# Two score matmuls of 64 stationary columns in place of one of 128, in the third of four attention layers

**Trace summary.** How to read it: one execution, slowest core, us unless ns; L and a number is a source line. 1 busy time by engine, 2 the same in 40 slices (tenths; PEclk the granted TensorE clock), 3 DMA queues, 4 the chain that set the end, 5 groups by cost and what they waited for, 6 DMA issues and landing times.

```text
span 2035.9 us, 31344 instructions
## 1 busy us (share of the span) xinstructions
PE 1965.3 (97%) x11694; PEld 1656.5 (81%) x11694; DVE 1441.9 (71%) x2823; ACT 780.0 (38%) x1583; POOL 590.6 (29%) x388
## 2 busy tenths in 40 slices
PE   7797899999999999999999999899999999999999
PEld 2133799999868888888888887799989899999987
DVE  6998577777856767667676676576767666676785
ACT  2241533433443344444444442443333334333332
POOL 4895411110032232232232214231222223122212
PEclk9999999999979999999999999999999999999999
DMA  4102100100020010111011001010100101010001
GB/s 143 43 0 47 52 28 19 34 28 3 2 70 27 30 50 27 35 45 31 30 45 37 21 8 57 24 38 23 37 27 27 37 24 37 24 37 27 27 1 42
DMA packets 29637, 68.36 MB, mean 34 GB/s; under 512 B 6128, under 2 KB 7280, under 8 KB 29488
## 3 DMA queue, kind: packets, MB, share of 16 engines
q1 hardware_dynamic: 28016, 63.74, 10.4%
q10 hardware_dynamic: 1472, 2.62, 0.4%
HBM read 59.99 MB, written 2.10 MB: 30 GB/s over the span
## 4 chain that ended last, share of the span: by engine, by line
PE 84%; DVE 6%; POOL 4%; issue 3%; ACT 1%; DMA 1%; SPq 0%; DVEq 0%; POOLq 0%; ACTq 0%
PE ps_y L368 7%; PE ps_y L370 7%; PE ps_y L369 7%; PE ps_q L368 7%; PE ps_q L369 7%; PE ps_q L370 7%; PE ps_s L636 6%; PE ps_kv L370 6%; PE ps_kv L369 6%; PE ps_kv L368 6%; PE ps_qT L621 3%; POOL pv_prod L1195 3%; PE ps_oT L368 2%; PE ps_oT L370 2%; PE ps_oT L369 2%
## 5 line engine op out<-in xcount | busy, mean ns | idle before, releaser
L1137 POOL TENSOR_TENSOR rnorm<-meansq,mhalf 128x5 f32<-128x5 f32 (+1 forms) x128 | 159.2, 1244 | 961.8 <-DVE meansq L1535 961.8
L1531 DVE TENSOR_REDUCE sumsq<-squares 128x5 f32<-128x640 f32 (+1 forms) x128 | 113.5, 887 | 287.2 <-ACT squares L936 287.2
L368 PE MATMUL ps_kv<-wqkv_hi,hT_hi 128*128 128x256 f32 (+1 forms) x1024 | 287.5, 281 | 1.5 <-DVE qk_hat L1550 1.5
L370 PE MATMUL ps_kv<-wqkv_hi,hT_lo 128*128 128x256 f32 (+1 forms) x1024 | 287.6, 281 | 0.0
L770 ACT ACTIVATE oT_hi<-ps_oT 128x512 fp32r<-128x512 f32 (+2 forms) x256 | 117.8, 460 | 442.5 <-PE ps_oT L370 441.4
L369 PE MATMUL ps_kv<-wqkv_lo,hT_hi 128*128 128x256 f32 (+1 forms) x1024 | 287.2, 280 | 0.0
L368 PE MATMUL ps_y<-wo_hi,oT_hi 128*128 128x512 f32 x608 | 253.4, 417 | 3.3 <-DVE oT_lo L1259 3.2
L368 PE MATMUL ps_q<-wqkv_hi,hT_hi 128*128 128x512 f32 (+1 forms) x640 | 247.0, 386 | 0.0
L370 PE MATMUL ps_q<-wqkv_hi,hT_lo 128*128 128x512 f32 (+1 forms) x640 | 245.7, 384 | 0.0
L369 PE MATMUL ps_q<-wqkv_lo,hT_hi 128*128 128x512 f32 (+1 forms) x640 | 245.5, 384 | 0.0
L370 PE MATMUL ps_y<-wo_hi,oT_lo 128*128 128x512 f32 x608 | 240.5, 396 | 0.0
(11 more groups left out here) (313 smaller groups left out, 4151.2 us busy)
## 6 DMA issues: line engine op xcount, KB each, us to landing
stage<-in_l_qkv SPq DMA_DIRECT2D x64, 384.0 KB, 3.1
stage<-in_l_o SPq DMA_DIRECT2D x36, 512.0 KB, 3.8
stage<-in_l_qkv SPq DMA_DIRECT2D x16, 288.0 KB, 2.9
v_by_head<-v_padded SPq DMA_DIRECT2D x32, 66.0 KB, 2.3
x<-in_x ACTq DMA_DIRECT2D x4, 512.0 KB, 8.5
ctxn<-in_ctx SPq DMA_DIRECT2D x4, 512.0 KB, 10.3
ctxT<-in_ctxT SPq DMA_DIRECT2D x1, 2048.0 KB, 8.1
out_x<-x SPq DMA_DIRECT2D x8, 256.0 KB, 2.0
```

Of the source, the lines that this page charges most:

```text
L368: pe.matmul(out, sh, mh, start=(k == 0), stop=False)
L370: last = pe.matmul(out, sl, mh, start=False, stop=(k == n - 1))
L1137: pool.tensor_tensor(rs[:, 0:k], ms[:, 0:k], mhalf[:, 0:k], ALU.pow).then_inc(sem("rnorm"), 1)
L1531: dve.tensor_reduce(ss[:, 0:nq], sq[:, 0:nq * d].rearrange("p (h c) -> p h c", h=nq), AX.X, ALU.add)\
```

**Old kernel.**

| what | value |
|---|---|
| time, median of 3 runs | 2038.93 us |
| profiled execution: its time, its span | 2037.74 us, 2035.9 us |
| TensorE matmul (PE) busy | 1965.3 us (97%), 11694 instructions |
| TensorE weight load (PEld) busy | 1656.5 us (81%), 11694 instructions |
| VectorE, ScalarE, GpSimd busy | 71%, 38%, 29% |
| chain of waits that ended last | PE 84%, DVE 6%, POOL 4%, issue 3% |
| score matmuls of line 636 in that chain | 6% of the span, all layers together |

**Reference program.**

```python
q = rmsnorm((hidden @ q_proj_w.T).reshape(16, 64, 32, 128).transpose(0, 2, 1, 3), q_norm_w)
k = rmsnorm((ctx    @ k_proj_w.T).reshape(16, 64,  8, 128).transpose(0, 2, 1, 3), k_norm_w)
v =         (ctx    @ v_proj_w.T).reshape(16, 64,  8, 128).transpose(0, 2, 1, 3)
k, v = jnp.repeat(k, 4, axis=1), jnp.repeat(v, 4, axis=1)
scores = jnp.einsum('bhqd,bhkd->bhqk', q, k) / np.sqrt(128) + mask      # 64 queries x 64 keys
attn = softmax(scores)
out = einsum('bhqk,bhkd->bhqd', attn, v).transpose(0, 2, 1, 3).reshape(16, 64, 4096) @ o_proj_w.T
```

**Patch.** In the third layer each score matmul is cut by heads. One head's 64 columns of qT are the stationary operand, and the result goes to PSUM partitions 0 to 63 or 64 to 127, so the two matmuls of a pair lie on the two halves of the array's columns. The moving operand is the same 64 columns of kT for both. Per step 4 matmuls become 8. The other layers keep one matmul (heads is 1, m is 128).

```diff
                     for hp in range(2):
                         for b in range(NB):
                             c = (hp * NB + b) * l.keys
-                            last = pe.matmul(ps["s"][:, c:c + l.keys], qT[0:d, (b * 2 + hp) * P:(b * 2 + hp + 1) * P],
-                                             kT[0:d, b * l.keys:(b + 1) * l.keys], start=True, stop=True)
+                            heads = 2 if l.tiles == 1 else 1
+                            m = P // heads
+                            for r in range(0, P, m):
+                                q = (b * 2 + hp) * P + r
+                                last = pe.matmul(ps["s"][r:r + m, c:c + l.keys], qT[0:d, q:q + m],
+                                                 kT[0:d, b * l.keys:(b + 1) * l.keys], start=True, stop=True)
                     last.then_inc(sem("s_mm"), 1)
```

**Forecast.** TensorE was taken to bound the third layer. A gain of 0.44 us a step from overlapping halves, less 0.32 us for changing the array's shape, left 0.12 us, 64 times 8 us: 2031 us, between 2008 and 2058.

**Outcome.** New time over old: 0.9967, so close to no change.

The changed kernel takes 2030.37 us (median of 6 runs, 2028.11 to 2032.98), against 2037.91 us for the kernel before in the same comparison: a ratio of 0.9967, with a 95% interval from 0.9955 to 0.998. That is 7.5 us less; the interval holds gains from 4.1 to 9.2 us.

A forecast was written before the change was run, and what follows sets the result against it.

The forecast's parts named there:

- TensorE bounds the third layer, so 64 steps pay for every change: Third layer: matmuls follow each other without a pause, so what the score block gains or loses counts 64 times.
- The load sets the distance of pairs, and half the columns take half of it: Score block: 64-column weight loads save about 55 ns each, some 56 ns a pair, from 111 ns a pair.
- The halves work side by side: Score block: the halves overlap, so a step's scores take 8 times 56 ns, 0.45 us, a gain of 0.44 us.
- One side remark: Score block: the 16 pairs, run on one half after the other, would take as long as before.
- Going to halves and back costs between 0.17 and 0.50 us a step; 0.32 was taken: Around the score block: unhidden loads of 55 and 111 ns, plus up to 0.17 us of emptying twice; 0.32 us taken.
- the two pauses: Before and after the score block: emptying the array at each change of shape, up to 0.17 us twice a step.
- The sum, 0.12 us a step and 8 us: Third layer: gain of 0.44 us less cost of 0.32 us leaves 0.12 us a step, 64 times 8 us.
- the best chance to a gain of over 0.3%: Whole kernel: chance 0.47 for faster by over 0.3%, 0.2 for within 0.3%, 0.33 for slower by over 0.3%.
- The slower side, 2058 us: Score block: array empties fully, halves overlap only in part; a step pays 0.50 us, gains 0.20, giving 2058 us.

**Why the prediction was right.**

The main cause of the 7.5 us is the difference of two larger sums in the third layer's score block, which makes about 5.4 of them. Cutting the four score matmuls of a step and letting the halves work side by side gains about 0.42 us a step, 27 us in all; going from the whole array to halves and back costs about 0.34 us a step, 22 us in all. Both sizes come from setting the trace of the changed kernel beside that of a run in which only two of the four matmuls were cut. That run took 2045.87 us, 8.4 us more than the kernel before: the cost was paid in full and the gain only by half, and 22 less 13.5 is 8.5. The trace of the changed kernel gives nearly the same by itself: 0.43 us gained and 0.355 us paid in a step.

The prediction was 2031 us, and 2030.37 us was measured. By its steps:

**TensorE bounds the third layer, so 64 steps pay for every change.** This held. In the stretch from 640 to 1190 us the matmul unit has no idle time by its records after the change either:

```profile
640.00:1190.00 550.00, 550.00 (x3660) 459.19 (x3658) 382.29 (x952) 231.72 (x518) 158.65 (x108) 1.00 0.11 35
```

Those are the busy us and counts of PE, PEld, VectorE, ScalarE and GpSimd, then the granted clock: 1.00, the level of 2.4 GHz. What the block of scores gained in a step, 0.084 us between the same two matmuls (the projection's last and the second one behind the block, 1.364 to 1.280 us), times 64 is 5.4 us, and the layer became 5.5 us shorter.

**The load sets the distance of pairs, and half the columns take half of it.** This held. 111 ns from one pair of load and matmul to the next were read for loads of 128 columns and 56 ns forecast for 64; the trace after shows 58 ns from load to load on one half, with the same 64 moving columns.

**The halves work side by side.** This was taken over from matmuls of the first layer on strips of 32 columns. The sign hung on it, and it held: the loads come in two rows that start 7 ns apart, and eight pairs a row at 58 ns make 0.46 us where eight pairs took 0.89. When only the order was changed, the four matmuls of one half ahead of the four of the other, the kernel took 2048.56 us, 18.2 us more than the changed kernel and 11.1 us more than the one before. With less of the overlap the change is a loss. The Trainium skill says of the array, in "TensorEngine Tiling (Array Packing)", section Key Properties, that different tiles can load and multiply in parallel. The two rows agree with that. One side remark did not hold: one half after the other was to take as long as before the change, 0.45 us a step more than side by side, and it took 0.28 us more, because the second row began 0.288 us after the first, ahead of the first row's last two loads.

**Going to halves and back costs between 0.17 and 0.50 us a step; 0.32 was taken.** It is 0.34 us by the runs with two and with four matmuls cut. The trace after shows the parts: the first score load starts 0.10 us after the point at which the next matmul could have started, where before it started 0.23 us ahead of that point; its own 55 ns are no longer hidden; behind the block the next load starts 0.15 us after the start of the last score matmul, 58 ns of which are the pair's own distance, so about 0.09 us is a pause; and that load of 128 columns lies open with 0.11 us. 0.10 + 0.055 + 0.09 + 0.11 is 0.355 us. The two loads cost what was forecast, 0.055 and 0.11; the two pauses, forecast at 0 to 0.34 us together, came to 0.19. The 0.32 was a choice near the middle of a range, without a row that shows the pauses, and over 0.44 it would have turned the sign; that it came so near is partly luck. With cut and whole matmuls in turn, one more such change in each step, the kernel took 2063.55 us, 17.7 us or 0.28 us a step more than with the same matmuls grouped. The same section of the Trainium skill says that changing the tiling mode drains the engine. The pauses of 0.10 and 0.09 us agree with that; the runs show the pauses and not what the array does in them.

**The sum, 0.12 us a step and 8 us.** It came out as 0.084 us in the steps, about 5.5 us in the layer. The measured 7.5 us has some 2 us more, which no changed instruction accounts for and which lie within the scatter of single runs: in the two profiled executions 1.7 us of it lie behind the layer, where the granted clock differed (0.97 before, 1.00 after, from 1240 to 1300 us). So that 2031 us was met within 1 us is luck in part, and the mechanism is what was right. The forecast also gave the best chance to a gain of over 0.3%: measured are 0.33%, with an interval from 0.20 to 0.45%, which leaves that open. The slower side, 2058 us, needed halves that overlap only in part, and the run with one half's matmuls ahead of the other's shows what that is like: 2048.56 us. Going to halves and back cost 0.34 us there in place of 0.50, and the gain, 0.14 us, was not far from the 0.20 of this side.

**What to carry to other kernels.**

Cutting a matmul with few moving columns over the halves of the array can pay where the load sets the pace and neighbours lie on different halves. Issue the halves in turn: one half after the other took 18.2 us more here. Count what going into the halved array and back costs on a busy TensorE (0.3 us here) against what each cut matmul gains (0.1 us here). Four cut matmuls in a row were a small gain and two a loss; by these numbers three would about break even, which is an estimate. Whole matmuls put between cut ones pay for another change and back, 0.28 us here. So gather what is cut into one block; that a block of more than four gains more follows from the same numbers, and no run shows it.

**What the runs showed of the hardware.**

TensorE seems to have reached the other half's matmuls before the first half was through with its own. With four matmuls (eight pairs) for one half ahead of four for the other, a second row of eight loads and eight matmuls began 0.288 us after the first row, when that one had started 6 of its 8 loads. The records don't name the half; that each row is one half's is read from their even distance of 58 ns and from the timing of each row's first pair. A load of the changed block lasts 137 ns by its record, but the next in its row starts 58 ns later: with these loads it is the distance, not the duration, that says what one costs.

The pause had about the same size going into the halved array and coming out of it, 0.10 and 0.09 us beyond the distance at which the matmul ahead of it is otherwise followed by the next, although the matmul ahead of the block has 512 moving columns and the ones in it have 64.
